# New orders of the same instructions on four engines, and fewer products over a zero tile

## The chip, the cores and the metric

The kernel is written in Bass for one Trainium2 chip and runs as one program on all 8 cores. Each core works alone on its own 2 of 16 sequences; the cores exchange nothing. The metric is the device time of one launch in microseconds, taken on the slowest core. Lower is better.

## What is computed

Four layers in a row over x of shape (16, 128, 128), that is sequence, token, channel. Each core has sequences b = 0 and 1.

```python
# L0: rotate channel pairs by theta, phi of the sequence
# L1: adapter: gelu(x @ down.T + b), an expert matrix chosen by domain_id, up, + residual, LayerNorm
x = ln(src) * (1.0 + scale) + shift                 # L2, scale/shift from a timestep embedding
q, k, v = x @ Wq + bq, x @ Wk + bk, x @ Wv + bv     # 16 heads of 8
probs = softmax(q @ k.T / sqrt(8) + attention_bias, masked)
x = x + (probs @ v) @ Wo + bo
h = ln(x) * g2 + beta2
x = x + gelu2(h @ W1 + b1) @ W2 + b2                # 128 -> 512 -> 128
# L3: LayerNorm and instance norm, gamma/beta from a subject embedding through four small products
probs = softmax(h @ router_w); gates = top-2 of 8, shared out
hid = relu(h @ exp_w1[e] + exp_b1[e])               # 8 experts, 128 -> 512
out = x + sum_e gates[e] * (hid @ exp_w2[e] + exp_b2[e])
```

All eight experts are computed for every token, with gates of zero for those not chosen.

## The kernel before

Nothing is planned at run time. Each engine has one list of steps written out by hand, and every step is a small function that first waits on semaphores for its operands and for its bank of PSUM and then issues its instructions. An engine works its list strictly in order, so a step that waits holds up all steps behind it. The lists stand in the bodies of `build`: GpSimd (from L441), ScalarE (from L649), TensorE (from L1009), VectorE (from L1500). SyncE issues all large transfers in a fixed order.

The stages, for b = 0 and 1:

- Start: VectorE reduces angles, ScalarE takes sines, TensorE chooses the adapter (`chosen_weights`, `chosen_bias`, `combined`), then `adapter_down`, `adapter_residual`, `adapter_up` give z1(b). VectorE normalizes twice (`stats(0..1,b)`, `moments`, `centred`, `scaled`, `plain_normed`), and the first wait of `centred` is for its row of gamma. The style embedding goes through `style_first` to `style_products` on TensorE and ScalarE, the timestep embedding through `embedding_products`. `turn_normed(b)` transposes, `modulated(b)` writes x2T.
- Attention: a step s is 4 heads of one sequence, s = 0 to 3 for b = 0 and 4 to 7 for b = 1. TensorE: `masks(s)` and `scores(s)` into one of 3 banks; VectorE: `maxima(half, s)` adds the bias and takes the maximum; ScalarE: `exps(half, s)`; TensorE: `transposes(s)`; ScalarE: `turned_high(s)`, VectorE: `turned_low(s)` split the result into two bf16 parts; TensorE: `context(s)`, 12 products of 9 columns. `keys(b)` on VectorE (k_bd) must end before `project_v(b)` and `scores`. q_g of sequence 0 is written by ScalarE in `queries(0, 0..3)`, that of sequence 1 by `query(1)` on ScalarE and `padded(1)` on GpSimd. Table loads on ScalarE are steps too (`table_tanh`).
- After attention: `context_normed`, `context_scaled`, `turn_context`, `context_turned`, `attention_out` (with `residual`), then `stats(2,b)`, `moments(2,b)`, `inverse_root(2,b)` on GpSimd, `attended_normed`, `turn_ff`, `ff_in`, `ff_bias`, `ff_up`, `gate`, `ff_gated`, `ff_down`, `stats(3,b)`, `inverse_root(3,b)`, `ff_normed` (nrm4), `turn_style`, `stats(4,b)`, `inverse_root(4,b)`, `style_in`, `style_centred`, `mixture_in`, `mixture_high`, `mixture_low` (hT_low), `router`.
- Experts: n = 8b + e. `expert_up(n)` needs hT_low(b), the low part of the weights (`weights_low(e)`, GpSimd) and a free bank. `hidden(n)` and `hidden_high(n)` follow on ScalarE or VectorE; `hidden_low(n)` is on GpSimd for even n and on VectorE for odd n. `expert_down(n)` needs it and `gated_sum(n-2)`. Each is 12 products of 128 columns. `gated_sum(n)` adds to acc, and after n = 7 and 15 SyncE writes the output.
- Weights arrive as f32 and are split: `weights_high(e)` on ScalarE, `weights2_high(e)` on VectorE, `weights_low(e)` and `weights2_low(e)` on GpSimd.

Between its steps TensorE runs `filler(bank, times)` (L749 to L752): products over `idle`, a tile of zeros, into a spare region. Nothing reads them.

Of the kernel before, what the change touches and what calls it, by code (L numbers as in the profile page):

```python
# [102 lines left out]
def build(nc, xT, bias, mask, flat, experts, out):  # L103
    with ExitStack() as ctx:
# [261 lines left out]
        def _(pool):  # L366
# [99 lines left out]
            weights_low(7)  # L466
            hidden_low(0)
# [4 lines left out]
            hidden_low(6)  # L472
            hidden_low(8)
# [5 lines left out]
        def _(act):  # L479
# [22 lines left out]
            def table_tanh():  # L502
                act.preload_act_table_set("exp_and_others")
# [155 lines left out]
            style_out()  # L659
            biased_both(0)  # L660
            style_log()
# [3 lines left out]
            queries(0, 3)  # L665
            table_tanh()
            values(0)
# [11 lines left out]
            query(1)  # L679
            turned_high(3)  # L680
            values(1)
            weights_high(0)
            weights_high(1)
            biased_out(0)
            weights_high(2)
            context_turned(0)
            weights_high(3)
            exps(0, 4)
            exps(1, 4)
            exps(0, 5)  # L690
            exps(1, 5)
            exps(0, 6)
            ff_in(0)
            turned_high(4)
            exps(1, 6)
            gate(0)
            gate(1)
            turned_high(5)
            exps(0, 7)
            exps(1, 7)  # L700
            turned_high(6)
            weights_high(4)
            turned_high(7)
            weights_high(5)
            weights_high(6)
            weights_high(7)
            output_in(0)
            context_turned(1)
            style_in(0)
            mixture_high(0)  # L710
            ff_in(1)
            route_exp(0)
            hidden(0)
            gate(2)
            gate(3)
            hidden_high(0)
            hidden_high(1)
            gates_turned(0)
            hidden(2)
            hidden_high(2)  # L720
            hidden_high(3)
            hidden(4)
            hidden_high(4)
            output_in(1)
            style_in(1)
            hidden_high(5)
            hidden(6)
            mixture_high(1)
            hidden_high(6)
            hidden_high(7)  # L730
            route_exp(1)
            hidden(8)
            hidden(10)
# [3 lines left out]
            hidden(12)  # L737
            gates_turned(1)
            hidden_high(11)
            hidden_high(12)  # L740
            hidden(14)
            hidden_high(13)
# [4 lines left out]
        def _(pe):  # L747
# [301 lines left out]
            transposes(1)  # L1049
            masks(5)  # L1050
            filler(spare(0), 3)
# [704 lines left out]
```

## Time and profile before

| | us |
|---|---|
| median of 3 runs | 80.14 (79.8 to 80.47) |
| the profiled execution, its own time | 79.8 |
| its span on the slowest core | 77.2 |
| spans of the eight cores | 76.4 to 77.2 |
| busy: TensorE, VectorE, ScalarE, GpSimd | 72.2, 58.8, 53.4, 41.4 |
| expert weights, issue to landing (median of 8) | 14.7 |

Times in the rows count from the start of the span. Matmul ends in the profile are modelled. A line such as L1301 is that of the helper, so all stats() have one line; which one is meant follows from its place in the order. An f32 product appears as two instructions.

### The profile page before, as it was taken

Reading aid. Unit: us, or ns where it says so; the run is one execution under the profiler, and the core shown is the slowest. Engines: PE = TensorE matmul, PEld = TensorE weight load, DVE = VectorE, ACT = ScalarE, POOL = GpSimd, SP = SyncE. Lnnn points to the kernel's source line nnn. Section 1 sums busy time; section 2 is a strip of 40 time slices with the busy share of each in tenths; the row PEclk is TensorE's granted clock in tenths of the full one; section 3 lists DMA queues with packets and bytes.
Section 4 is the critical chain, followed back from the end, with each engine's and each line's share of the span. In section 5 each row is a group of like instructions: output and inputs, shape, how many; then the busy total and the mean of one; then the engine's idle time right before and its main releaser. Section 6 shows DMA issues by size and latency. Waiting matters only on the chain.

```text
span 77.1 us, 2330 instructions; the slowest of 8 cores (76.4 to 77.2 us)
## 1 busy us (share of the span) xinstructions
PE 72.0 (93%) x825; PEld 57.8 (75%) x825; DVE 58.8 (76%) x236; ACT 53.4 (69%) x146; POOL 41.7 (54%) x61
## 2 busy tenths in 40 slices
PE   3999999969999999999999999999999999979960
PEld 1327778754379985368979987998999999869940
DVE  3898559866969568877996588569699888799940
ACT  0627564499999897978995323799879889855300
POOL 3338047006600789992599789991992608441400
PEclk9999999999999999999999999999999999999999
DMA  0839999989999996100000000000000000010001
GB/s 14 178 109 256 269 283 323 247 276 318 324 338 368 361 304 221 38 4 0 0 9 0 0 0 0 0 9 0 0 4 9 0 0 0 0 43 0 0 0 38
DMA packets 3751, 8.37 MB, mean 109 GB/s; under 512 B 691, under 2 KB 2068, under 8 KB 3740
## 3 DMA queue, kind: packets, MB, share of 16 engines
q1 hardware_dynamic: 3552, 8.08, 34.2%
q10 hardware_dynamic: 188, 0.14, 0.8%
q8 instruction: 6, 0.10, 0.5%
q14 instruction: 5, 0.04, 0.2%
HBM read 8.09 MB, written 0.13 MB: 107 GB/s over the span
## 4 chain that ended last, share of the span: by engine, by line
PE 93%; DVE 2%; issue 1%
PE bank L752 24%; PE bank L889 9%; PE bank L1004 5%; PE bank L900 5%; PE bank L988 5%; PE bank L1006 5%; PE bank L990 5%; PE bank L989 5%; PE bank L1005 5%; PE bank L940 3%; PE bank L947 3%; PE bank L876 2%; PE bank L954 2%; PE bank L972 1%; PE bank L914 1%; PE bank L915 1%
## 5 line engine op out<-in xcount | busy, mean ns | idle before, releaser
L752 PE MATMUL bank<-idle 128*128 128x256 bf16 (+2 forms) x161 | 21.3, 274 | 1.2 <-DVE idle L1164 1.2
L752 PEld LDWEIGHTS bank<-idle 128*128 128x128 bf16 x161 | 13.2, 101 | 5.0 <-issue 2.8
L426 POOL TENSOR_TENSOR w_low<-w_sb,w_high 128x512 bf16<-128x512 f32 x8 | 9.6, 1205 | 7.9 <-DVE w_high L1465 7.9
L439 POOL TENSOR_TENSOR hide_low<-hide,hide_high 128x512 bf16<-128x512 f32 x8 | 9.2, 1158 | 8.2 <-ACT hide_high L647 8.1
L1004 PE MATMUL bank<-w_high,hide_high 128*128 128x128 bf16 x64 | 11.2, 219 | 0.6 <-DVE acc L1497 0.6
L1006 PE MATMUL bank<-w_high,hide_low 128*128 128x128 bf16 x64 | 11.2, 219 | 0.0
L1005 PE MATMUL bank<-w_low,hide_high 128*128 128x128 bf16 x64 | 11.2, 219 | 0.0
L988 PE MATMUL bank<-hT_high,w_high 128*128 128x128 bf16 x64 | 11.1, 219 | 0.0
L990 PE MATMUL bank<-hT_high,w_low 128*128 128x128 bf16 x64 | 11.1, 219 | 0.0
L989 PE MATMUL bank<-hT_low,w_high 128*128 128x128 bf16 x64 | 11.1, 219 | 0.0
L640 ACT ACTIVATE hide<-bank,mat_sb 128x128 f32<-128x128 f32 x32 | 9.1, 366 | 2.6 <-PE bank L990 1.5
L647 ACT ACTIVATE hide_high<-hide 128x512 bf16<-128x512 f32 x16 | 9.3, 630 | 1.4 <-DVE hide L1478 1.3
L583 ACT ACTIVATE probs<-negs,negmax 128x128 f32<-128x128 f32 x32 | 9.9, 390 | 0.0
L422 POOL TENSOR_TENSOR w_low<-w_sb,w_high 128x512 bf16<-128x512 f32 x8 | 9.3, 1187 | 0.3 <-ACT w_high L555 0.3
L889 PE MATMUL bank<-k_bd,q_g 128*128 128x512 f32 x16 | 8.2, 602 | 0.6 <-DVE k_bd L1330 0.6
L1347 DVE CUSTOM_DVE_ANT_0 negs<-bank,bias_sb 128x128 f32<-128x128 f32 x32 | 7.3, 287 | 1.2 <-PE bank L889 0.9
L1486 DVE SCALAR_TENSOR_TENSOR hide_low<-hide,hide_high 128x512 bf16<-128x512 f32 x8 | 7.2, 913 | 0.8 <-ACT hide_high L647 0.8
L1362 DVE TENSOR_TENSOR pT_low<-bank,pT_high 128x512 bf16<-128x512 f32 x8 | 5.4, 686 | 2.2 <-ACT pT_high L589 2.0
L1004 PEld LDWEIGHTS bank<-w_high,hide_high 128*128 128x128 bf16 x64 | 6.2, 98 | 1.1 <-issue 0.7
L988 PEld LDWEIGHTS bank<-hT_high,w_high 128*128 128x128 bf16 x64 | 6.3, 99 | 0.5 <-issue 0.3
L1497 DVE SCALAR_TENSOR_TENSOR acc<-bank,gates,acc 128x128 f32<-128x128 f32 x16 | 5.5, 346 | 1.4 <-PE bank L1006 1.3
L989 PEld LDWEIGHTS bank<-hT_low,w_high 128*128 128x128 bf16 x64 | 6.3, 98 | 0.0
(208 smaller groups left out, 177.0 us busy)
## 6 DMA issues: line engine op xcount, KB each, us to landing
w_sb<-in_experts SPq DMA_DIRECT2D x8, 512.0 KB, 15.4
bias_sb<-in_bias SPq DMA_DIRECT2D x4, 512.0 KB, 9.6
mat_sb<-in_flat SPq DMA_DIRECT2D x1, 516.0 KB, 13.8
mat_sb<-in_flat SPq DMA_DIRECT2D x3, 128.0 KB, 4.7
mat_sb<-in_flat SPq DMA_DIRECT2D x1, 192.0 KB, 5.4
mat_sb<-in_flat SPq DMA_DIRECT2D x1, 144.0 KB, 4.9
x_sb<-in_xT SPq DMA_DIRECT2D x1, 128.0 KB, 2.5
out<-acc SPq DMA_DIRECT2D x2, 64.0 KB, 2.2
```

Source lines behind the costliest of these rows:

```text
L422: pool.tensor_tensor(w1_low[:, e, :], w_sb[:, e, 0:FF], w1_high[:, e, :], ALU.subtract).then_inc(s_w_low, 1)
L426: pool.tensor_tensor(w2_low[:, e, :], w_sb[:, e, FF:], w2_high[:, e, :], ALU.subtract).then_inc(s_w2_low, 1)
L583: ins = act.activation(probs[:, b, h, :], negs[:, g, j, :], ACT.Exp, scale=-1.0, bias=negmax[:, b, h:h + 1])
L647: act.activation(hide_high[:, slot, :], hide[:, slot, :], ACT.Copy if on_act(n) else ACT.Relu).then_inc(s_high, 1)
L752: pe.matmul(bank, idle[:, 0:128], idle[:, 0:bank.shape[1]], start=True, stop=True)
L889: pe.matmul(score_bank(s)[:, :], q_g[:, b, g, :], k_bd[:, b, :, :].rearrange("p j k -> p (j k)"), start=False, stop=True).then_inc(s_score, 1)
L988: pe.matmul(bank[:, col], w1_high[:, e, col], hT_high[:, b, :], start=True, stop=False)
L989: pe.matmul(bank[:, col], w1_high[:, e, col], hT_low[:, b, :], start=False, stop=False)
L990: ins = pe.matmul(bank[:, col], w1_low[:, e, col], hT_high[:, b, :], start=False, stop=True)
L1004: pe.matmul(down_bank(n), hide_high[:, slot, tok], w2_high[:, e, col], start=(c == 0), stop=False)
L1005: pe.matmul(down_bank(n), hide_high[:, slot, tok], w2_low[:, e, col], start=False, stop=False)
L1006: ins = pe.matmul(down_bank(n), hide_low[:, slot, tok], w2_high[:, e, col], start=False, stop=(c == FC - 1))
```

## The change

On each of the four engines the steps are called in another order. No function is changed, and every step is called as often as before. The counts of `filler` change: those of 256 columns from 82 to 49, those of 128 columns from 68 to 12; the first eleven of 512 columns stay. The two waits ahead of `filler(spare(1), ...)` move with it. Of the diff the core is shown, TensorE up to the experts almost whole:

```diff
@@ GpSimd
-            biased_both(1)
             biased_out(1)
             weights2_low(0)
+            biased_both(1)
+            padded(1)
             weights2_low(1)
-            padded(1)
...
             weights_low(2)
-            weights_low(3)
             weights2_low(3)
             weights2_low(4)
+            weights_low(3)
             inverse_root(3, 0)
-            weights2_low(5)
-            weights2_low(6)
+            weights_low(4)
             inverse_root(4, 0)
             inverse_root(2, 1)
-            weights2_low(7)
-            weights_low(4)
             weights_low(5)
+            weights2_low(5)
+            hidden_low(0)
             weights_low(6)
             weights_low(7)
-            hidden_low(0)
...
             hidden_low(6)
+            weights2_low(6)
+            weights2_low(7)
             hidden_low(8)
@@ ScalarE
             style_out()
+            biased_out(0)
+            style_log()
             biased_both(0)
-            style_log()
...
+            values(0)
             table_tanh()
-            values(0)
...
+            turned_high(0)
             exps(0, 2)
-            turned_high(0)
+            query(1)
+            exps(1, 2)
             turned_high(1)
-            exps(1, 2)
             exps(0, 3)
             exps(1, 3)
             turned_high(2)
-            query(1)
+            weights_high(0)
             turned_high(3)
+            weights_high(1)
             values(1)
...
@@ TensorE
-            filler(P[7][:, 0:256], 8)
+            filler(P[7][:, 0:256], 1)
+            adapter_down(0)
+            filler(P[7][:, 0:256], 2)
             combined()
-            adapter_down(0)
             adapter_down(1)
             adapter_residual(0)
-            filler(P[7][:, 0:256], 3)
+            filler(P[7][:, 0:256], 2)
+            adapter_up(0)
             adapter_residual(1)
-            adapter_up(0)
+            filler(P[7][:, 0:256], 1)
             adapter_up(1)
             style_first()
-            filler(P[7][:, 0:256], 12)
+            filler(P[7][:, 0:256], 7)
             style_hidden()
+            filler(P[7][:, 0:256], 5)
+            style_second()
             filler(P[7][:, 0:256], 7)
-            style_second()
+            style_third()
             embedding_products()
-            filler(P[7][:, 0:256], 2)
-            style_third()
-            filler(P[7][:, 0:256], 2)
+            filler(P[7][:, 0:256], 1)
+            style_products()
+            turn_normed(0)
             masks(0)
-            filler(P[7][:, 0:256], 2)
-            turn_normed(0)
             masks(1)
-            style_products()
-            filler(P[7][:, 0:256], 4)
+            filler(P[7][:, 0:256], 3)
             project_k(0)
             turn_normed(1)
             project_q(0)
+            project_v(0)
             scores(0)
+            scores(1)
             masks(2)
-            project_v(0)
-            scores(1)
+            project_k(1)
             scores(2)
             masks(3)
+            transposes(0)
+            masks(4)
+            project_q(1)
             scores(3)
-            masks(4)
-            transposes(0)
             transposes(1)
             masks(5)
-            filler(spare(0), 3)
+            project_v(1)
+            context(0)
+            transposes(2)
+            scores(4)
+            context(1)
+            transposes(3)
+            scores(5)
             masks(6)
-            project_k(1)
-            filler(spare(0), 10)
-            context(0)
-            filler(spare(0), 5)
-            context(1)
-            transposes(2)
-            project_q(1)
-            transposes(3)
-            filler(spare(0), 11)
-            project_v(1)
-            filler(spare(0), 4)
+            masks(7)
             context(2)
-            filler(spare(0), 9)
+            filler(spare(0), 2)
             context(3)
-            scores(4)
+            scores(6)
+            turn_context(0)
             residual(0)
-            turn_context(0)
-            scores(5)
+            transposes(4)
             attention_out(0)
-            scores(6)
-            masks(7)
             scores(7)
             ff_bias(0)
-            transposes(4)
+            transposes(5)
+            context(4)
             turn_ff(0)
-            transposes(5)
+            pe.wait_ge(p_sty_sb, 5)
+            pe.wait_ge(p_soft, 2)
+            filler(spare(1), 4)
             ff_bias(1)
             ff_up(0)
             ff_up(1)
             residual_again(0)
-            context(4)
             transposes(6)
             ff_down(0)
             ff_down(1)
-            context(5)
-            pe.wait_ge(p_sty_sb, 5)
-            pe.wait_ge(p_soft, 2)
-            filler(spare(1), 3)
             transposes(7)
             ff_bias(2)
-            filler(spare(1), 8)
+            context(5)
             context(6)
-            filler(spare(1), 15)
+            filler(spare(1), 6)
             context(7)
-            filler(P[4][:, 0:256], 4)
+            filler(P[4][:, 0:256], 2)
             turn_style(0)
-            filler(P[4][:, 0:256], 4)
+            filler(P[4][:, 0:256], 2)
+            residual(1)
             turn_context(1)
-            residual(1)
-            filler(P[4][:, 0:256], 5)
+            filler(P[4][:, 0:256], 6)
             attention_out(1)
-            filler(P[4][:, 0:256], 24)
+            filler(P[4][:, 0:256], 6)
             router(0)
-            turn_ff(1)
-            filler(P[4][:, 0:256], 3)
-            ff_bias(3)
+            filler(P[4][:, 0:256], 2)
             expert_up(0)
             expert_up(1)
+            turn_ff(1)
+            filler(P[4][:, 0:256], 2)
+            ff_bias(3)
+            expert_up(2)
             ff_up(2)
             ff_up(3)
-            expert_up(2)
+            residual_again(1)
             expert_up(3)
...
@@ VectorE
-            rotation_cosine(0)
-            rotation_cosine(1)
-            chosen_bias_out()
             down_cosine(0)
-            chosen_weights_out()
             down_cosine(1)
             down_rotated(0)
             down_rotated(1)
+            chosen_weights_out()
+            chosen_bias_out()
+            rotation_cosine(0)
+            rotation_cosine(1)
...
             moments(0, 0)
+            stats(0, 1)
             centred(0)
-            stats(0, 1)
             moments(0, 1)
+            centred(1)
+            scaled(0)
             embedding_sum()
...
             modulated(1)
-            style_gamma()
+            values_low(0)
             maxima(0, 0)
...
             style_mean(0)
+            style_centred(0)
             stats(2, 1)
+            mixture_in(0)
             moments(2, 1)
-            style_centred(0)
-            mixture_in(0)
-            attended_normed(1)
             mixture_low(0)
             logits(0)
             logits_max(0)
+            attended_normed(1)
...
```

## Rows read from the trace of the kernel before

**Rows 1.** The page: busy time of TensorE, granted clock and DMA by slices, the chain

```profile
PE 72.2 (94%) x825; PEld 57.8 (75%) x825; DVE 58.8 (76%) x236; ACT 53.4 (69%) x146; POOL 41.4 (54%) x61
...
PEclk9999999999999999999999999999999999999999
DMA  0949899999899995000000000000000000010001
...
PE 93%; DVE 2%; issue 1%
```

**Rows 2.** The page's costliest groups, the products over the zero tile: busy us, mean ns

```profile
L752 PE MATMUL bank<-idle 128*128 128x256 bf16 (+2 forms) x161 | 21.4, 274 | 1.2 <-DVE idle L1164 1.2
```

**Rows 3.** Chain in order of time: start us, us, what, number of instructions

```profile
1.18 4.87 PE bank L752 x11
...
40.72 0.86 PE bank L752 x15
...
43.98 2.62 PE bank L752 x24
```

**Rows 4.** Timeline of TensorE: start us, us, line, instruction, idle time before it

```profile
17.13 1.10 PE L889 MATMUL bank<-k_bd,q_g 128*128 128x512 f32 x2 [0.60 <-DVE k_bd L1330]
...
35.07 1.16 PE L947 MATMUL bank<-h2T,mat_sb 128*128 128x128 f32 x8
...
42.15 0.27 PE L959 MATMUL bank<-mat_sb,nrm 128*128 128x128 f32 x1
...
47.15 0.69 PE L940 MATMUL bank<-ffb_sb 4*128 4x256 f32 x2
47.77 0.23 PE L988 MATMUL bank<-hT_high,w_high 128*128 128x128 bf16 x1
...
62.08 0.22 PE L1004 MATMUL bank<-w_high,hide_high 128*128 128x128 bf16 x1
...
63.42 0.22 PE L988 MATMUL bank<-hT_high,w_high 128*128 128x128 bf16 x1
```

**Rows 5.** Timeline of VectorE from the first attention output to the last sum

```profile
31.07 0.29 DVE L1301 BATCH_NORM_STATS2 st<-bank 128x6 f32<-128x128 f32 x1
...
38.44 0.29 DVE L1301 BATCH_NORM_STATS2 st<-bank 128x6 f32<-128x128 f32 x1
...
40.87 0.41 DVE L1310 TENSOR_SCALAR nrm<-bank,mv,rstd 128x128 f32<-128x128 f32 x1
...
44.02 0.30 DVE L1301 BATCH_NORM_STATS2 st<-bank 128x6 f32<-128x128 f32 x1 [0.73 <-PE bank L925]
...
44.46 0.41 DVE L1397 TENSOR_SCALAR h3c<-bank,h_mean,style_g 128x128 f32<-128x128 f32 x1
...
45.92 0.83 DVE L1411 TENSOR_TENSOR hT_low<-hT,hT_high 128x128 bf16<-128x128 f32 x1
...
74.56 0.35 DVE L1497 SCALAR_TENSOR_TENSOR acc<-bank,gates,acc 128x128 f32<-128x128 f32 x1 [0.37 <-PE bank L1006]
```

**Rows 6.** Timeline of VectorE up to the keys of sequence 0

```profile
11.08 0.35 DVE L1315 SCALAR_TENSOR_TENSOR nrm<-bank,mv,mat_sb 128x128 f32<-128x128 f32 x1 [0.53 <-DVE mv L1305]
...
16.23 0.75 DVE L1330 SCALAR_TENSOR_TENSOR k_bd<-bank,vec_sb 128x512 f32<-128x512 f32 x1 [0.59 <-PE bank L833]
```

**Rows 7.** Timeline of ScalarE up to the first exponentials

```profile
15.91 0.41 ACT L551 ACTIVATE x2p<-x2T,both_b 128x128 f32<-128x128 f32 x1
...
19.69 3.03 ACT L583 ACTIVATE probs<-negs,negmax 128x128 f32<-128x128 f32 x10
```

**Rows 8.** Timeline of VectorE among the experts

```profile
67.70 1.34 DVE L1486 SCALAR_TENSOR_TENSOR hide_low<-hide,hide_high 128x512 bf16<-128x512 f32 x1
...
69.23 0.68 DVE L1478 TENSOR_TENSOR hide<-bank,mat_sb 128x512 f32<-128x512 f32 x1
...
70.60 0.69 DVE L1486 SCALAR_TENSOR_TENSOR hide_low<-hide,hide_high 128x512 bf16<-128x512 f32 x1
```

More of the change, by code:

```diff
@@ L721, in _ @@
             hidden_high(3)
+            gates_turned(0)
             hidden(4)
             hidden_high(4)
-            output_in(1)
-            style_in(1)
             hidden_high(5)
             hidden(6)
+            style_in(1)
             mixture_high(1)
             hidden_high(6)
+            hidden(8)
+            output_in(1)
+            route_exp(1)
+            hidden(10)
             hidden_high(7)
-            route_exp(1)
-            hidden(8)
-            hidden(10)
             hidden_high(8)
@@ L737, in _ @@
             hidden(12)
+            hidden_high(11)
             gates_turned(1)
-            hidden_high(11)
             hidden_high(12)
+            hidden_high(13)
             hidden(14)
-            hidden_high(13)
             hidden_high(14)
@@ L1135, in _ @@
             expert_down(5)
-            expert_down(6)
             expert_up(11)
             expert_up(12)
+            expert_down(6)
             expert_up(13)
+            expert_down(7)
             turn_gates(1)
-            expert_down(7)
             expert_up(14)
+            expert_down(8)
             output_bias(1)
-            expert_down(8)
             expert_down(9)
+            expert_up(15)
             expert_down(10)
-            expert_up(15)
             expert_down(11)
@@ L1531, in _ @@
             keys(0)
+            style_gamma()
             modulated(1)
-            style_gamma()
+            values_low(0)
             maxima(0, 0)
             maxima(1, 0)
+            maxima(0, 1)
             weights2_high(0)
-            maxima(0, 1)
             maxima(1, 1)
+            keys(1)
             maxima(0, 2)
             maxima(1, 2)
+            weights2_high(1)
+            turned_low(0)
             maxima(0, 3)
             maxima(1, 3)
-            values_low(0)
-            turned_low(0)
             turned_low(1)
-            keys(1)
-            weights2_high(1)
+            maxima(0, 4)
+            maxima(1, 4)
             turned_low(2)
             turned_low(3)
+            maxima(0, 5)
             values_low(1)
@@ L1594, in _ @@
             route(2, 0)
+            hidden(1)
             route(3, 0)
+            weights2_high(6)
             gate_weights(0)
-            hidden(1)
+            ff_gated(2)
             gate_sum(0)
             gate_shares(0)
-            ff_gated(2)
+            ff_gated(3)
+            hidden(3)
             gate_out(0)
-            ff_gated(3)
+            stats(3, 1)
+            moments(3, 1)
             hidden_low(1)
-            hidden(3)
-            stats(3, 1)
+            hidden(5)
+            ff_normed(1)
+            hidden_low(3)
             output_base(0)
-            moments(3, 1)
-            hidden_low(3)
-            ff_normed(1)
-            hidden(5)
             stats(4, 1)
+            gated_sum(0)
             moments(4, 1)
-            gated_sum(0)
             style_mean(1)
@@ L1616, in _ @@
             style_centred(1)
-            hidden(7)
             gated_sum(2)
             mixture_in(1)
+            mixture_low(1)
+            hidden_low(5)
+            hidden(7)
             gated_sum(3)
-            mixture_low(1)
+            logits(1)
             gated_sum(4)
-            logits(1)
+            route(0, 1)
             logits_max(1)
-            route(0, 1)
-            hidden_low(5)
-            hidden_low(7)
             hidden(9)
-            gated_sum(5)
             route(1, 1)
+            weights2_high(7)
             route(2, 1)
@@ L1633, in _ @@
             gate_weights(1)
+            gated_sum(5)
             gate_sum(1)
             gate_shares(1)
+            hidden_low(7)
             gate_out(1)
@@ L1638, in _ @@
             hidden(11)
+            gated_sum(7)
+            hidden(13)
             hidden_low(9)
-            gated_sum(7)
+            hidden_low(11)
             output_base(1)
-            hidden_low(11)
             gated_sum(8)
-            hidden(13)
             gated_sum(9)
+            hidden_low(13)
             gated_sum(10)
-            hidden_low(13)
             hidden(15)
```

75 lines of the change are left out of this document (31 added, 44 removed).

## The prediction

> **What bounds the kernel now.** I read the page first. TensorE is busy for 94% of the span, the chain that ended last is TensorE for 93%, and the granted clock is full in all forty slices [rows 1]. That looks like a kernel bound by TensorE, but the page's costliest groups split the busy time: 161 products go over the zero tile (L752), and they are busy for 21.4 us [rows 2]. They compute nothing. They fill times in which the next real product waits, and since the queue is in order they also delay it when its operand comes early. So I asked for the chain in order of time. Eleven products of 512 columns take 4.87 us, or 0.44 us each; 24 of 256 columns take 2.62 us, or 0.109 us each; 15 of 128 columns take 0.86 us, or 0.057 us each [rows 3]. The first eleven run at half the pace of the others (0.44 against 2 x 0.109). After its start the view of the waits gives TensorE only two, of 0.6 us each, one of them in the timeline [rows 4], so the question is which operand was ready before the filler ahead of it had ended.
>
> Two places show it best. nrm4(0) is written at 40.87 + 0.41 = 41.28, but turn_style(0) starts at 42.15, because 15 fillers and context(7) stand between; hT_low(0) is written at 45.92 + 0.83 = 46.75, but expert_up(0) starts at 47.77, because ff_bias(3) starts at 47.15 and takes 0.62 [rows 3, 4, 5]. Once the experts have begun, TensorE carries the end: twelve products take 0.67 us (two steps from 62.08 to 63.42) and 32 such steps are 21.4 us of the 26.8 us from expert_up(0) to the last gated sum at 74.56 [rows 4, 5]. So the time is what comes before expert_up(0), plus a stretch that is mostly real products.
>
> **The change, part by part.** It removes 33 fillers of 256 columns (82 to 49) and 56 of 128 columns (68 to 12), which at the prices above is 33 x 0.109 + 56 x 0.056 = 6.7 us of TensorE; the first eleven stay. No real work is added or removed on any engine, nor any DMA, so the rest is a matter of when each operand is ready. I followed the new orders by hand. Each step starts when its engine is free or its operand is there, and durations are those of the old rows. From VectorE to TensorE I take 0.15 us (k_bd ends at 16.98 and the product that waits for it starts at 17.13 [rows 4, 6]), for the other hand-overs up to 0.1. The transfers stay as they are: by the slices they end near slice 16 of 40, some 31 us [rows 1], and no step of the new order takes weights before the old landing times. The checkpoints:
>
> *To keys(0).* adapter_down(0) no longer stands behind eight fillers and combined(). VectorE makes the two rotated down weights before the two rotations. By the walk adapter_up(0) starts at 8.66 and the first centred() at 10.2, against 11.08 [rows 6]. Then the order on VectorE puts stats(0,1) and both centred() ahead of the embedding. style_products (0.54) now stands ahead of turn_normed(0), and that eats some. keys(0) starts at 14.8, against 16.23: 1.4 us earlier. Unknown here is a pause of 0.53 us before the first centred() [rows 6], for which I see no reason. I left it where it is. If it falls on the other side of stats(0,1), 0.4 us of the gain go; if the work moved ahead of it covers it, another 0.3 us come.
>
> *To the first exps.* project_v(0) now stands ahead of scores(0) and both wait for keys(0); the first of them did so before, with 0.60 us idle on TensorE [rows 4]. ScalarE runs biased_out(0) and biased_both(0), two steps of 0.41, before the queries, where one stood before (x2p at 15.91), so 0.35 us more are in the way [rows 7]. values_low(0) goes ahead of the maxima and costs 0.3 us. Yet exps(0,0) starts at 18.4, against 19.69 [rows 7]: 1.3 us earlier.
>
> *First sequence.* exps and the turned probabilities alternate closely, query(1) no longer waits for turned_high(2), scores(4) and scores(5) run before context(2), and 42 fillers become 2. context(3) ends at 27.3; attention_out(0) no longer stands behind scores(5) and a residual. stats(2,0) starts at 29.4, against 31.07: 1.7 us [rows 5]. The cover here is that padded(1) on GpSimd ends at 23.3, just as scores(4) wants it; a late query(1) makes scores(4) late next, and then exps(0,4).
>
> *Feed-forward of sequence 0.* The old queue put scores(7), ff_bias(0), transposes(4) and (5) and ff_bias(1) between nrm3 and ff_up(0) at 35.07 [rows 4]. In the new queue scores(7) and ff_bias(0) are done by then, ff_up(0) starts at 32.5 (2.6 us earlier) and stats(3,0) at 35.5, against 38.44 (2.9) [rows 5]. On GpSimd inverse_root(3,0) now waits for weights_low(3), which costs 0.5 us; ff_normed(0) is at 37.5, against 40.87 (3.3). turn_style(0) follows at 38.1, against 42.15 (4.1), since only six short fillers and two of 256 columns stand there instead of 8 + 15 short and four [rows 4].
>
> *To the experts.* Before, stats(2,1) waited 0.73 us for attention_out(1), with style_centred(0) at 44.46 behind it, and mixture_low(0) stood behind attended_normed(1), which itself waited for GpSimd. mixture_low(0) took 0.83 us beside a GpSimd step [rows 5]. Now style_centred(0) goes first and attended_normed(1) last; nothing runs on GpSimd beside mixture_low(0), for which I take 0.28. ff_bias(3), turn_ff(1) and two fillers move behind expert_up(1), and the 24 fillers are 6. From turn_style(0) to expert_up(0) there are 3.1 us by the walk, against 5.6: expert_up(0) at 41.2, against 47.77, so 6.6 us earlier. That agrees with the 6.7 us of fillers taken away.
>
> *The experts.* Here part of it is given back. Moved in are ff_bias(3) (0.62) and turn_ff(1) (0.11). If nothing else changed, the last sum would come 26.8 + 0.7 = 27.5 us after expert_up(0); that is the lower bound. The walk gives 28.7 us. Work packed earlier finds VectorE and GpSimd late: weights2_low(6) and (7) come behind hidden_low(6), and in the last eight steps hidden_low() of VectorE falls beside one of GpSimd, where it takes 1.34 instead of 0.69 [rows 8]. TensorE waits some 2.5 us in all in this stretch, most of it at expert_down(7), (10) and (12). The last gated sum is then at 41.2 + 28.7 = 69.9.
>
> The last sum at 74.56 stood 2.6 us before the end of the span of 77.2 [rows 5]. So the span is 69.9 + 2.6 = 72.5, that is 4.7 less. The profiled execution took 79.8 for its span of 77.2, and the median is 80.14; 80.14 - 4.7 = 75.4.
>
> **A rule against the change.** The granted clock is full in every slice, and yet the first eleven products, which TensorE runs from a standstill, go at half the pace of the later ones [rows 1, 3]. The Trainium skill (TensorE: Matmul & The Clock Gate, "What's actually happening") says that the throttled state is the default and only activity releases it. Fewer fillers mean more idle time; the walk leaves the longest gap at 0.75 us (before project_v(0)) and 1.8 us in all between 15 and 27 us. By that rule the product times could double there. That is a rival with its price below, worked out from the rows.
>
> **The rivals.**
> *The experts swallow it.* GpSimd and VectorE, not TensorE, set the pace of the experts, and the lead won before them is lost at their waits. For it: hidden_low of 1.34 us, and sixteen weight steps on GpSimd that must end before their expert. Against it: per pair of experts TensorE needs four steps of 0.67, 2.7 us, and VectorE one hidden() of 0.68, one hidden_low() of 0.69 and two sums of 0.35, 2.1 us [rows 5, 8]. If half of the 4.7 us goes, the span is 74.9 and the time 77.8. Chance 0.17; the likeliest case, at or below about 77, has 0.71.
> *The fillers only covered waits.* Then operands come as late as before and idle time takes the place of the fillers. The rows of turn_style(0) and expert_up(0) speak against it (0.9 and 1.0 us of ready operands). The time would be 79.4 to 80.9. Chance 0.05.
> *The clock falls* (the other side). In a stretch of idle gaps between 15 and 41 us TensorE goes back to the pace of the first products, 0.44 against 0.22 for 512 columns. The real work there is some 20 us at full pace. Each microsecond of it at half pace costs one more while TensorE is what is waited for; from 4.7 us on, the gain is gone. With 8 us it is 75.4 + 8 = 83.4. Against it: the two idle stretches of 0.6 us did nothing to the pace. Chance 0.07.
>
> **How the numbers follow.** The likeliest case by itself spans 74.2 (experts as long as before: 1.2 less) to 77.0 (0.4 from the pause before centred, 1.2 from hand-overs that a hand walk takes too short). The range reaches up to the first rival: 74.0 to 77.8. A change of about 1% is what a measurement of this kernel can tell from none. Faster: 0.71 + 0.17 = 0.88; within 1%: 0.05; slower: 0.07.
>
> **What would show it.** In the new profile: L752 x72 with about 13 us busy; k_bd at about 14.8; stats(2,0) at 29.4; ff_up(0) at 32.5; turn_style(0) at 38.1; expert_up(0) at 41.2; last gated sum at 69.9; idle time of TensorE about 5 us more than before, spread in pieces under 0.8 us. The step to doubt most is the length of the experts; next the 3.1 us from turn_style(0) to expert_up(0). A granted clock below full in any slice, or 128-column products more than 0.06 us apart, would mean the last rival.

## The result and the profile after

The changed kernel takes 74.46 us (median of 4 runs, 74.18 to 74.61), the kernel before on the same chip 80.31. The ratio is 0.9275, with a 95% interval of 0.9218 to 0.9332. The forecast was 75.4 with a range of 74.0 to 77.8. The profiled execution took 74.18 us for a span of 72.4, where before it was 79.8 for 77.2: 4.8 us came out of the span and 0.8 out of the time of the launch that lies outside it.

The page of the changed kernel, the lines that answer to [rows 1] and [rows 2]:

```profile
PE 67.4 (93%) x736; PEld 51.7 (71%) x736; DVE 56.4 (78%) x236; ACT 52.6 (73%) x146; POOL 42.7 (59%) x61
...
PEclk9999999999999999999999999999999999999999
DMA  0949999989999999600000000000000000100001
...
PE 86%; ACT 7%; DVE 1%; issue 1%; ACTq 0%
...
L752 PE MATMUL bank<-idle 128*128 128x256 bf16 (+2 forms) x72 | 13.8, 319 | 1.2 <-DVE idle L1159 1.2
```

The granted clock stayed full, and the transfers end near 30 us as before (in the 17th slice of 1.81 us, before in the 16th of 1.93). The zero products are 72, busy for 13.8 us instead of 21.4. ScalarE now has 7% of the chain.

The view of TensorE's waits, whole:

```profile
PE bank L752 <- DVE idle L1159: 1.2, 1, 1.2
PE bank L844 <- DVE k_bd L1325: 0.5, 1, 0.5
PE bank L900 <- ACT probs L583: 0.3, 1, 0.3
```

A wait for a gated sum among the experts is gone. The same view of the kernel before has it:

```profile
PE bank L1004 <- DVE acc L1497: 0.6, 1, 0.6
```

The timeline of TensorE, which answers to [rows 4] (start, us, line, instruction, idle time before it):

```profile
14.23 0.60 PE L811 MATMUL bank<-sty,sty_sb 64*128 64x2 f32 x4
14.77 0.33 PE L825 MATMUL bank<-mat_sb,nrm 128*128 128x128 f32 x1
...
17.00 0.49 PE L844 MATMUL bank<-mat_sb,x2T 128*128 128x128 f32 x2 [0.51 <-DVE k_bd L1325]
...
33.94 1.16 PE L947 MATMUL bank<-h2T,mat_sb 128*128 128x128 f32 x8
...
39.34 0.27 PE L959 MATMUL bank<-mat_sb,nrm 128*128 128x128 f32 x1
...
42.33 0.38 PE L752 MATMUL bank<-idle 128*128 128x256 bf16 x2
42.55 0.22 PE L988 MATMUL bank<-hT_high,w_high 128*128 128x128 bf16 x1
```

The timeline of VectorE, which answers to [rows 5] and [rows 6]:

```profile
10.50 0.30 DVE L1296 BATCH_NORM_STATS2 st<-bank 128x6 f32<-128x128 f32 x1 [0.43 <-PE bank L787]
10.72 0.34 DVE L1310 SCALAR_TENSOR_TENSOR nrm<-bank,mv,mat_sb 128x128 f32<-128x128 f32 x1
...
13.47 0.35 DVE L1305 TENSOR_SCALAR nrm<-nrm1b,mv,rstd 128x128 f32<-128x128 f32 x1
...
15.14 0.41 DVE L1280 TENSOR_SCALAR x2T<-bank,ada 128x128 f32<-128x128 f32 x1 [0.58 <-PE bank L825]
...
16.19 0.75 DVE L1325 SCALAR_TENSOR_TENSOR k_bd<-bank,vec_sb 128x512 f32<-128x512 f32 x1 [0.39 <-PE bank L833]
...
30.67 0.30 DVE L1296 BATCH_NORM_STATS2 st<-bank 128x6 f32<-128x128 f32 x1 [0.33 <-PE bank L925]
...
36.91 0.30 DVE L1296 BATCH_NORM_STATS2 st<-bank 128x6 f32<-128x128 f32 x1 [0.58 <-PE bank L954]
...
38.78 0.41 DVE L1305 TENSOR_SCALAR nrm<-bank,mv,rstd 128x128 f32<-128x128 f32 x1
...
42.06 0.29 DVE L1406 TENSOR_TENSOR hT_low<-hT,hT_high 128x128 bf16<-128x128 f32 x1
...
69.45 0.35 DVE L1492 SCALAR_TENSOR_TENSOR acc<-bank,gates,acc 128x128 f32<-128x128 f32 x1 [0.37 <-PE bank L1006]
```

On ScalarE the first exponentials, beside [rows 7]:

```profile
19.65 0.69 ACT L583 ACTIVATE probs<-negs,negmax 128x128 f32<-128x128 f32 x2
```

The checkpoints, in us (before is core 7 and after core 2, in each the slowest of its execution; the walk is the one of the prediction):

| checkpoint | before | walk | after | gain |
|---|---|---|---|---|
| keys(0) | 16.23 | 14.8 | 16.19 | 0.0 |
| exps(0,0) | 19.69 | 18.4 | 19.65 | 0.0 |
| stats(2,0) | 31.07 | 29.4 | 30.67 | 0.4 |
| ff_up(0) | 35.07 | 32.5 | 33.94 | 1.1 |
| stats(3,0) | 38.44 | 35.5 | 36.91 | 1.5 |
| turn_style(0) | 42.15 | 38.1 | 39.34 | 2.8 |
| expert_up(0) | 47.77 | 41.2 | 42.55 | 5.2 |
| last gated sum | 74.56 | 69.9 | 69.45 | 5.1 |

Read downwards, the start gives nothing, the gain grows from stats(2,0) to expert_up(0), and the experts keep it.

### The profile page after: what moved, and what is told of

Same layout as the page of the kernel before. It is cut to its first block, busy times and chain, and to the rows that moved or that the text cites. A ratio compares the mean times of both kernels' runs of the same rounds, so it can differ in the third digit from the quotient of the medians.

```text
span 72.4 us, 2152 instructions; the slowest of 8 cores (71.5 to 72.4 us)
## 1 busy us (share of the span) xinstructions
PE 67.4 (93%) x736; PEld 51.7 (71%) x736; DVE 56.4 (78%) x236; ACT 52.6 (73%) x146; POOL 42.7 (59%) x61
## 4 chain that ended last, share of the span: by engine, by line
PE 86%; ACT 7%; DVE 1%; issue 1%; ACTq 0%
PE bank L752 15%; PE bank L889 6%; PE bank L1004 6%; PE bank L900 6%; PE bank L988 5%; PE bank L1006 5%; PE bank L990 5%; PE bank L1005 5%; PE bank L989 5%; PE bank L940 3%; PE bank L947 3%; PE bank L954 3%; ACT probs L583 2%; ACT L503 2%; ACT q_g L562 1%; PE bank L876 1%
## 5 line engine op out<-in xcount | busy, mean ns | idle before, releaser
L752 PE MATMUL bank<-idle 128*128 128x256 bf16 (+2 forms) x72 | 13.8, 319 | 1.2 <-DVE idle L1159 1.2
L439 POOL TENSOR_TENSOR hide_low<-hide,hide_high 128x512 bf16<-128x512 f32 x8 | 10.7, 1349 | 3.1 <-ACT hide_high L647 3.1
L752 PEld LDWEIGHTS bank<-idle 128*128 128x128 bf16 x72 | 6.9, 108 | 4.5 <-issue 2.7
L1005 PEld LDWEIGHTS bank<-w_low,hide_high 128*128 128x128 bf16 x64 | 6.3, 98 | 0.0
L990 PEld LDWEIGHTS bank<-hT_high,w_low 128*128 128x128 bf16 x64 | 6.3, 98 | 0.0
```

Of the source, the lines that this page charges most:

```text
L439: pool.tensor_tensor(hide_low[:, slot, :], hide[:, slot, :], hide_high[:, slot, :], ALU.subtract).then_inc(s_low_pool, 1)
L752: pe.matmul(bank, idle[:, 0:128], idle[:, 0:bank.shape[1]], start=True, stop=True)
L990: ins = pe.matmul(bank[:, col], w1_low[:, e, col], hT_high[:, b, :], start=False, stop=True)
L1005: pe.matmul(down_bank(n), hide_high[:, slot, tok], w2_low[:, e, col], start=False, stop=False)
```

## The experiments

### Counts and orders apart

*fillers_only*: the orders of before, 72 zero products.

```diff
-            filler(P[7][:, 0:256], 12)
+            filler(P[7][:, 0:256], 8)
...
-            filler(spare(0), 11)
+            filler(spare(0), 1)
...
-            filler(P[4][:, 0:256], 24)
+            filler(P[4][:, 0:256], 10)
```

> The orders of the kernel before on every engine, with only 72 products over the zero tile instead of 161, spread in proportion (11 of 512 columns kept, 29 and 20 of 256, 2 and 10 of 128). Theory A, that orders and fillers work together: most fillers of the old order stand in waits, and only those before context(7), turn_style(0), router(0) and a few in the prologue stand before ready operands. About 0.6 us at context(7) and turn_style(0), 0.9 at expert_up(0), 0.3 in the prologue: 78.2 to 78.9. Theory B, that the fillers were the whole cost: 74 to 75.5. Theory C, that fillers only cover waits: 79.8 to 80.6, the time of the kernel before.

Measured: 78.34 us, ratio 0.9761 (0.9696 to 0.9826), in the range of theory A.

*orders_only*: the orders of after, 161 zero products.

```diff
-            filler(spare(1), 6)
+            filler(spare(1), 15)
...
-            filler(P[4][:, 0:256], 6)
+            filler(P[4][:, 0:256], 24)
             router(0)
```

> The new orders on every engine, with 161 products over the zero tile as before, set beside the steps where the old order has them. Theory A: the new orders have short waits only, so most of the 6.7 us of added products lengthen the path: 78.5 to 80. Theory C, that the orders do it all and fillers cover waits: 74.3 to 75.5. Theory B, that orders do nothing: 80 to 80.6.

Measured: 80.77 us, ratio 1.007 (1.0027 to 1.0112), above the ranges of all three theories. The products that are added, 6.7 us of work, cost 6.3 against the changed kernel, 5.9 of it in the span: most of them lie in front of ready operands and few in waits. So the new orders bring nothing by themselves, and the lower counts under the old orders bring 1.8 us. Together they bring 5.85.

The spans say it more clearly, since 0.8 of the 1.8 lies outside them. Median spans of the slowest core are 77.5 us before, 76.5 in fillers_only, 78.5 in orders_only and 72.6 in the changed kernel: 1.0 less, 1.0 more, and 4.9 less for both together. The old orders could use little of the time of the fillers, since operands came late. The page of fillers_only agrees:

```profile
PEclk9999999999999999999999996599999999999999
...
PE 64%; ACT 12%; POOL 8%; DVE 8%; issue 4%; ACTq 0%; DVEq 0%; POOLq 0%
```

TensorE had 93% of the chain before; here it has 64%, and the granted clock falls once, to the lower level, on this core. So the 1.0 us holds such a fall; what the fewer products would bring without it was not measured.

### No zero products but the first eleven

*after_bare* and *before_bare* drop every later one:

```diff
-            filler(P[7][:, 0:256], 7)
...
-            filler(P[4][:, 0:256], 6)
             router(0)
```

> The new orders with no products over the zero tile but the first eleven of 512 columns. If TensorE keeps its pace: the fillers of the prologue go from before ready operands (some 0.5 us there) and those before router(0) and turn_style(0) leave another 0.3: 73.3 to 74.2. If the pace falls to half (0.11 us from one 128-column product to the next instead of 0.056), in any longer stretch: 77 or more, and a granted clock below full in some slices.

> The old orders with no products over the zero tile but the first eleven. Theory A with the pace kept: fillers_only plus at most 0.5 us more gain, 77.8 to 78.8. With the pace lost in the stretch from 23 to 29 us, where the old order has few real products, or in the one from 40 to 47: 80 or more.

Measured: after_bare 78.56 us, ratio 0.9793 (0.9736 to 0.9849), and before_bare 82.06, 1.0217 (1.0149 to 1.0286), both as expected for a lost pace. The clock line of after_bare, then that of before_bare:

```profile
PEclk9999965555799999999996555579999999999999
```

```profile
PEclk9999995555599999999997555579999999999999
```

Both have two stretches at half speed, 1.2 of 2.4 GHz. In before_bare the first of them, at 12 to 22 us, is not where it was expected. In after_bare the second begins at 40.8 us and takes in the first expert steps: expert_up(0) starts at 43.79 and expert_up(1) at 45.03, 1.24 us for twelve products instead of 0.67. So the rival of the clock is real. It did not strike the changed kernel, but 61 products less cost it 4.1 us. The Trainium skill (TensorE: Matmul & The Clock Gate, "What's actually happening") has the throttled state as the default, released by activity; by that rule work without a result can pay for itself, and these two runs agree.

*no_late_fill* keeps the 40 products up to masks(1) and drops the 32 behind it.

> The kernel after without the 32 products over the zero tile behind masks(1), that is with those of the prologue only. Theory K, that they keep the pace of TensorE: the prologue stays at full pace, and the first expert steps run at half, 12 products in 1.3 us instead of 0.67, somewhere between 42 and 50 us: 75.5 to 77. Rival, that only the fillers of the prologue matter for it: 73.9 to 74.4.

Measured: 78.5 us, ratio 0.9791 (0.9754 to 0.9828), 1.5 above the range of theory K. Its clock line:

```profile
PEclk9999999999999999999997555559999999999999
```

The start keeps its clock, and a stretch from some 41 us on, with the first experts in it, loses it. Set beside after_bare, this says that the early group guards the start and the late group the stretch around the first experts. The 32 late ones are 20 of 256 and 12 of 128 columns, by the prices of [rows 3] 2.9 us of work, and are worth 4.0 us, of which 3.6 are in the span (76.2 against 72.6). Which of them are needed was not tried.

### The start

*turn_first* corrects what I took for the fault of the step to keys(0): turn_normed(0) had its operand at 13.82 (13.47 + 0.35) and started at 14.77, behind style_products().

```diff
-            style_products()
             turn_normed(0)
+            style_products()
             masks(0)
```

> The kernel after with one step moved: turn_normed(0) ahead of style_products() on TensorE. Theory P, that the small products of the style embedding in the queue held x2T: the transpose can start at 14.2 instead of 14.77, modulated(0) at 14.6 instead of 15.14, keys(0) 0.5 us earlier than 16.19, and the end 0.3 to 0.5 earlier: 73.9 to 74.2. Rival: ScalarE, with its two biased copies and the table load ahead of the first exps(), holds that stretch: exps(0,0) stays at 19.65 and the time at 74.3 to 74.6.

Measured: 74.18 us (73.83 to 74.29), ratio 0.9262 (0.9212 to 0.9311). The time is in the range of theory P, but the keys were to come 0.5 us earlier. TensorE's turn_normed(0), and k_bd on VectorE, one fence each:

```profile
14.13 0.27 PE L825 MATMUL bank<-mat_sb,nrm 128*128 128x128 f32 x1
```

```profile
16.06 0.75 DVE L1325 SCALAR_TENSOR_TENSOR k_bd<-bank,vec_sb 128x512 f32<-128x512 f32 x1 [0.74 <-PE bank L833]
```

The transposition came 0.64 us earlier, the keys only 0.13: project_k(0) stood next behind masks(0), masks(1) and three zero products and started at 15.63. The ratio's interval overlaps that of the changed kernel, so a gain of the 0.3 us in the medians is not shown.

*prologue_old* takes the lists of TensorE and VectorE up to keys(0), with their zero products, from the kernel before.

```diff
-            filler(P[7][:, 0:256], 5)
-            style_second()
             filler(P[7][:, 0:256], 7)
-            style_third()
+            style_second()
             embedding_products()
...
-            stats(0, 1)
             centred(0)
+            stats(0, 1)
```

> The kernel after with the lists of TensorE and VectorE up to keys(0) as they were before, with the 40 products over the zero tile that the old list has there in place of 29. Theory P, from the two traces (keys(0) at 16.23 and 16.19): the new prologue brought nothing, so keys(0) stays within 0.15 us and the time at 74.2 to 74.8. Rival, the step as I had predicted it: the old prologue is 1.4 us longer, 75.6 to 76.0.

Measured: 74.62 us, ratio 0.931 (0.9263 to 0.9358).

```profile
16.61 0.75 DVE L1324 SCALAR_TENSOR_TENSOR k_bd<-bank,vec_sb 128x512 f32<-128x512 f32 x1 [0.59 <-PE bank L833]
```

The keys are 0.4 later, not within the 0.15 that was expected, and the time is 0.16 longer, which the intervals can't tell from nothing. So the new start on TensorE and VectorE brought some 0.4 us at the keys and 0.2 in the time. The rival, 1.4 us, is out.

*keys_sooner* follows up both. It takes in the edit of turn_first.

```diff
             biased_out(0)
+            biased_both(0)
             style_log()
-            biased_both(0)
...
+            turn_normed(0)
             style_products()
-            turn_normed(0)
             masks(0)
-            masks(1)
-            filler(P[7][:, 0:256], 3)
             project_k(0)
             turn_normed(1)
             project_q(0)
+            masks(1)
```

> The changed kernel with turn_normed(0) ahead of style_products(), and with project_k(0), turn_normed(1) and project_q(0) ahead of masks(1); the three products over the zero tile between masks(1) and project_k(0) are dropped, and biased_both(0) comes before style_log() on ScalarE. With turn_normed(0) first, the first modulated() wrote x2T from 14.65 to 15.06, but project_k(0) started at 15.63, behind a mask product and three products over the zero tile; keys(0) stood at 16.06 and the first exponentials at 19.52, in a span of 72.0. Theory A (the operands are ready and the queue delays them): project_k(0) starts at about 15.2, keys(0) at 15.65, the q_g steps at 16.1 and the first exponentials at about 19.2, 0.3 to 0.4 earlier; carried to the end this gives 73.8 to 73.9 against about 74.2. Theory B (the start no longer sets the end): the same 74.2 as with turn_normed(0) alone. Theory C (TensorE loses its pace with three products less there): the granted clock falls in some slices between 10 and 20 us and the time is above 75.

Measured: 74.48 us (73.83 to 75.02), ratio 0.9275 (0.9229 to 0.9321). On core 5, first VectorE, then TensorE, then ScalarE:

```profile
15.73 0.75 DVE L1324 SCALAR_TENSOR_TENSOR k_bd<-bank,vec_sb 128x512 f32<-128x512 f32 x1 [0.39 <-PE bank L833]
...
16.87 1.89 PE L889 MATMUL bank<-k_bd,q_g 128*128 128x512 f32 x4
...
18.20 1.28 ACT L503 ACT_TABLE_LOAD   x1
19.49 0.69 ACT L583 ACTIVATE probs<-negs,negmax 128x128 f32<-128x128 f32 x2
```

On core 1, the slowest, its page and TensorE:

```profile
PEclk9999999996599999999999999999999999999999
...
17.35 3.40 PE L889 MATMUL bank<-k_bd,q_g 128*128 128x512 f32 x4
```

The keys did come 0.33 us earlier than in turn_first, on core 5 of both (15.73 against 16.06). The first exponentials did not: they start at 19.49, against 19.52 there, where 19.2 was expected. ScalarE works q_g, v_high and a table load of 1.28 us without a pause up to them, so the path to the exponentials goes over its queue and not over the keys. In the one run in which every core kept its clock the time was 73.83, which turn_first reached too. In three of the six runs one core had a mean clock of 0.977. The profiled one is among them: it fell to half pace at the first scores, where four products then take 3.40 us instead of 1.89, and the slowest core sets the time. Whether the three zero products less or the moved mask product did this was not run apart. turn_first has the lowest median of all kernels that were run.

### The stretch to the experts

*late_normed* puts two things back: stats(2,1) and moments(2,1) ahead of style_centred(0) and mixture_in(0), and attended_normed(1) ahead of mixture_low(0).

```diff
+            stats(2, 1)
+            moments(2, 1)
             style_centred(0)
-            stats(2, 1)
             mixture_in(0)
-            moments(2, 1)
+            attended_normed(1)
             mixture_low(0)
             logits(0)
             logits_max(0)
-            attended_normed(1)
```

> The kernel after with three steps of VectorE back in the old order: stats(2,1) and moments(2,1) ahead of style_centred(0) and mixture_in(0), attended_normed(1) ahead of mixture_low(0). Theory: the two waits that the old order had there are back; mixture_low(0) starts at about 43.5 instead of 42.06, and beside weights_low(5) of GpSimd it takes 0.8 instead of 0.29; expert_up(0) starts 1.4 to 1.9 us later and the time is 75.8 to 76.4. Rival: the experts absorb it, 74.3 to 74.9.

Measured: 75.84 to 79.06 us in six runs, 75.84, which is in the expected range, in the only one in which all cores kept their clock (span 74.0); with one such run there is no ratio. In the profiled execution core 7 kept it too: there hT_low stands at 43.68 with 0.83 us and expert_up(0) at 44.57, 2.0 later than in the changed kernel, of which 1.6 are left in the span. Core 4 didn't keep it. Its page and VectorE:

```profile
PEclk9999999999999999999999975899999999999998
```

```profile
41.91 0.30 DVE L1296 BATCH_NORM_STATS2 st<-bank 128x6 f32<-128x128 f32 x1 [0.86 <-PE bank L925]
...
42.36 0.41 DVE L1392 TENSOR_SCALAR h3c<-bank,h_mean,style_g 128x128 f32<-128x128 f32 x1
...
43.49 0.41 DVE L1305 TENSOR_SCALAR nrm<-bank,mv,rstd 128x128 f32<-128x128 f32 x1 [0.28 <-POOL rstd L406]
43.82 0.83 DVE L1406 TENSOR_TENSOR hT_low<-hT,hT_high 128x128 bf16<-128x128 f32 x1
```

So this order on VectorE is worth some 1.4 to 1.6 us (75.84 against 74.46, spans 74.0 against 72.4), by one undisturbed run. Two waits stand in front of the operand of the experts: stats(2,1) waits 0.86 for attention_out(1), and style_centred(0) behind it starts at 42.36, where the changed kernel has it at 40.65; and attended_normed(1) waits 0.28 for GpSimd. The operand then falls beside a GpSimd step (1.15 us from 43.35 on). What each of the two moves is worth was not run apart. The length of 0.29 without and 0.83 with such a step agrees with what I took. That TensorE, waiting longer, then lost its pace and 1.8 to 3.2 us more was not in my expectation.

*ff_first* puts turn_ff(1), two zero products and ff_bias(3) back ahead of expert_up(0).

```diff
+            turn_ff(1)
+            filler(P[4][:, 0:256], 2)
+            ff_bias(3)
             expert_up(0)
             expert_up(1)
-            turn_ff(1)
-            filler(P[4][:, 0:256], 2)
-            ff_bias(3)
             expert_up(2)
```

> The kernel after with turn_ff(1), two fillers and ff_bias(3) back ahead of expert_up(0) and (1). Theory: attended_normed(1) ends at 43.6, so turn_ff(1) starts at 43.75 and expert_up(0) at 44.7 instead of 42.55; 0.95 us of that work no longer stands behind it: the end is 1.0 to 1.3 us later, 75.4 to 75.8. Rival, that TensorE has slack among the experts: 74.3 to 74.9.

Measured: 76.43 us, ratio 0.9549 (0.9483 to 0.9615). TensorE's timeline:

```profile
44.06 0.33 PE L929 MATMUL bank<-mat_sb,nrm 128*128 128x128 f32 x1 [0.95 <-DVE nrm L1305]
...
47.33 0.22 PE L988 MATMUL bank<-hT_high,w_high 128*128 128x128 bf16 x1 [0.65 <-ACT hide L640]
```

The moved work is 1.1 us (expert_up(0) starts at 45.17), but it brings two waits: turn_ff(1) waits 0.95 for attended_normed(1), with expert_up(0) behind it, whose hT_low is written by 42.76; and expert_up(2) waits 0.65 for ScalarE, since turn_ff(1) and ff_bias(3) no longer fill the time in which hidden(0) is made. The median is 2.0 us longer, against 1.0 to 1.3 expected. In two of its four runs cores had a mean clock of 0.977 (76.65 and 76.99 us); by the other two (76.21 and 76.05) the order costs 1.7 us, about the two waits together.

*pe_tail_old* takes TensorE's list from router(1) to expert_up(15) from the kernel before, where expert_down(6) and the last expert_up(15) stand elsewhere and the steps between are interleaved otherwise.

```diff
+            expert_down(6)
             expert_up(11)
             expert_up(12)
-            expert_down(6)
             expert_up(13)
-            expert_down(7)
             turn_gates(1)
+            expert_down(7)
             expert_up(14)
-            expert_down(8)
             output_bias(1)
+            expert_down(8)
             expert_down(9)
-            expert_up(15)
             expert_down(10)
+            expert_up(15)
```

> The kernel after with TensorE's list from router(1) to expert_up(15) as before; the other engines keep the new order. Theory: the wait of 0.77 us that stood before expert_down(9) comes back in part, since output_bias(1) and expert_up(15) no longer cover hidden_low(): 74.8 to 75.3. Rival: the last stretch became shorter by the order on VectorE, not by that on TensorE: 74.3 to 74.6.

Measured: 76.17 us, ratio 0.9487 (0.9455 to 0.9519). VectorE, then TensorE:

```profile
63.16 2.25 DVE L1481 SCALAR_TENSOR_TENSOR hide_low<-hide,hide_high 128x512 bf16<-128x512 f32 x2
```

```profile
66.24 0.22 PE L1004 MATMUL bank<-w_high,hide_high 128*128 128x128 bf16 x1 [1.23 <-DVE acc L1492]
```

expert_down(9) waits 1.23 us for a gated sum that stands behind two hidden_low() of together 2.25, beside one of GpSimd (1.22 us from 63.63 on). The new interleaving of the tail is worth 1.7 us, against a price of 0.3 to 0.8 that I had expected. The wait is 1.2 of it; where the rest arises is not shown.

### What lies outside the span

*before_wide* joins the 82 products of 256 columns of the kernel before in pairs of 512, with four left over where a count was odd: 39 instructions less (43 in place of 82), not 41, and the same columns.

```diff
-            filler(P[4][:, 0:256], 24)
+            filler(P[4][:, :], 12)
```

> The kernel before with pairs of its 256-column products over the zero tile joined to one of 512 columns: the same columns and the same time on TensorE, 41 products fewer. Theory N, that the time outside the span of the cores (2.6 us with 161 of them, 1.8 with 72 or 11) goes with the number of instructions: the span stays at 77.5 and the time outside is 1.8 to 2.3, 79.3 to 79.8. Rival, that it goes with something else of the kernel before: 79.9 to 80.4.

Measured: 79.41 us, ratio 0.9889 (0.9863 to 0.9916), in the range of theory N. Its spans are those of before (median of the slowest core 77.6, against 77.7). The time outside the span is 1.78 us (median; 1.76 to 1.88), against 2.58 for the kernel before, measured beside it. So the 0.8 us can be had without any change of the work. Its cause stays open: after_bare and before_bare, with fewer instructions, have 1.80 and 1.75, but no_late_fill, with fewer than the changed kernel, has 2.47 against 1.86.

## Why the prediction was right, and where it was not

**"To keys(0)" failed**, by all of its 1.4 us. The first centred() did come 0.4 earlier (10.72 against 11.08), but I let style_products() start as soon as it was its turn. It needs the chain of small style products with a ScalarE step after each, the last of which ends at 13.94; it started at 14.23, and turn_normed(0) stood behind it until 14.77, 0.95 us after its operand was there. That is 0.9 of the 1.4. The other 0.5 is that centred() was to start at 10.2; most of it was lost before adapter_up(0), which started at 9.04, for 8.66 in the walk. Between the two, from centred(0) to the end of plain_normed(0), it took 3.10 us (10.72 to 13.82), as before 3.00 (11.08 to 14.08, by the row below).

```profile
13.74 0.34 DVE L1310 TENSOR_SCALAR nrm<-nrm1b,mv,rstd 128x128 f32<-128x128 f32 x1 [0.19 <-ACT rstd L542]
```

The chain of style products was late at least in part because zero products stand in front of its ready operands, the very fault that the change removes elsewhere. Three of its steps had their operands at 10.87, 12.14 and 12.94 and started at 11.47, 12.34 and 13.36. The last of them in the changed kernel, ScalarE's step first, then TensorE:

```profile
12.68 0.26 ACT L515 ACTIVATE sty<-bank,vec_sb 128x2 f32<-128x2 f32 x1 [0.54 <-PE bank L801]
```

```profile
12.51 0.93 PE L752 MATMUL bank<-idle 128*128 128x256 bf16 x7
13.36 0.28 PE L805 MATMUL bank<-sty,mat_sb 128*64 128x2 f32 x2
```

No run took only these products away. turn_first and keys_sooner gave the keys 0.46 us of the 0.9 back. What stood in the way next were the masks and three zero products ahead of project_k(0), and the modulation: in turn_first its last step ends at 14.55 and x2T starts at 14.65, though the transposition is done by 14.40. prologue_old shows some 0.4 us at the keys for the whole new start on TensorE and VectorE. The pause of 0.53 us before centred() became a wait of 0.43 for adapter_up(1); its cause before was not tried.

**From keys(0) to expert_up(0) the walk was right.** It had 26.4 us there (41.2 - 14.8), measured are 26.4 (42.55 - 16.19), before 31.5. Between, the checkpoints stay within 0.2 us of the walk plus its late start. The two terms named for the last stretch are shown by runs: style_centred(0) first and attended_normed(1) last on VectorE is 1.4 to 1.6 us (late_normed), ff_bias(3) and turn_ff(1) behind the first experts 1.7 to 2.0 (ff_first). They are not to be added, as each moves the waits of the other. For the 2.8 us from keys(0) to turn_style(0) there is only the walk: no run took an order of that stretch back, nor those of GpSimd and ScalarE by themselves.

**"The experts" was mis-sized**: 28.7 us by the walk, 26.9 measured, even under the lower bound of 27.5 that I had given for "nothing else changed". That bound took the waits of before as fixed, and they went too. Counted from the steps, real work is 32 x 0.67 = 21.4, plus 4.8 for the other products and 0.3 to the last sum, so TensorE waits some 0.4 us and not 2.5. The long hidden_low() of [rows 8] mostly left VectorE: over its eight the mean is 0.74 us, against 0.91 before. It did not vanish: the mean of the eight on GpSimd went from 1.16 to 1.35, so the two engines still meet, and there it costs the experts nothing that shows. pe_tail_old shows that the new interleaving of expert_up and expert_down in the tail has 1.7 us of it. The rival in which the experts swallow the gain fell with this.

**0.8 us outside the span** was not foreseen; I took that time as fixed. In the sum the start came 1.4 later than forecast, the experts were 1.8 shorter, the stretch behind the last sum was 0.3 longer (72.4 - 69.45 = 2.95, for 2.6), and 0.8 went outside the span: the forecast ended 0.9 too high, and its span of 72.5 met the 72.4 only because these misses cancelled. That is luck.

**The clock** kept its pace as forecast, but the margin is thinner than a chance of 0.07 says. Of the kernels near to the changed one, no_late_fill, late_normed, keys_sooner and two runs of ff_first had cores that fell, and so had fillers_only. My evidence, two idle times of 0.6 us without effect, was too little for it.

**"About 5 us more idle"** did not follow from the prediction's own terms: 6.7 us less of work in 4.7 us less of span is 2.0 more idle. Nor did it show: the page has 72.2 of 77.2 and 67.4 of 72.4 busy, 5.0 idle in both. Ends of matmuls are modelled and cover short waits, so it was no sign to ask for. L752 x72 at 13.8 us was near the 13 forecast; for the same reason the 21.4 of [rows 2] is more than the fillers cost, which by the prices of [rows 3] is 17.7 us.

## What to carry to other kernels

In a queue that is worked in order, first split the busy time into real and filling work, and then ask of each real step whether its operand was there earlier. Following the new lists by hand gave the span within 0.1 us here, but single stages were off by 1.4 and 1.8, so check the stages and not only the end. Alone, the lower counts brought 1.8 us and the new orders nothing; together they brought 5.85, so test them as one change. And take filling products away in small groups with a look at the granted clock of every core: the late ones here guard a pace that costs more than they do (4.0 us against 2.9).

## What was not expected of the hardware

A single core can lose its clock while the other seven keep it, with the same program: in keys_sooner core 1 has a mean granted clock of 0.977 and a span of 72.8, the others 1.000 and 71.2 to 72.0. That fall costs about 1 us, and in late_normed such falls cost 1.8 to 3.2 us. And zero products of 512 columns in place of about twice as many of 256 leave the span as it is and take 0.8 us out of the time outside it (before_wide); why is open.
